# Token stage of a language model block: feature map argument made once per head, and another order within a turn

### What is the reference?

```python
# token stage, per batch of 2048 tokens: h = embedding of the token, projected to 256 columns, times 16
h = tok_ref(x, emb_0..3, proj_0..3)
h = h + attn_ref(layernorm(h), Wq, Wk, Wv, Wo, fmq_w, fmq_b, fmk_w, fmk_b, rms_w)
h = h + ffn_ref(layernorm(h), ...)          # softmax attention over quarters of nested width

def hedgehog(x, w, b):                      # x: 8 heads x 32
    y = einsum("bhnd,ed->bhne", x, w) + b
    return concatenate([exp(y), exp(-y)], axis=-1)      # 64 features a head

def attn_ref(x, ...):
    q, k, v = split(x @ Wq.T), split(x @ Wk.T), split(x @ Wv.T)
    q, k = hedgehog(q, fmq_w, fmq_b) * 64 ** -0.5, hedgehog(k, fmk_w, fmk_b)
    # causal linear attention, by chunks; S is 64 x 32 a head
    attn = where(tril, qi @ ki.T, 0); o = attn @ vi + qi @ S; S = S + ki.T @ vi
    o = o * rsqrt(mean(o * o, -1) + 1e-5) * rms_w
    return o @ Wo.T
```

### What does the change do?

The argument y of the feature map is made once for each head: the prepared weights lose their negated half, and q and k need two products each instead of four. ScalarE writes exp(y) and exp(-y) from the same bank, by a scale and a bias of either sign. Four heads now lie in one tile of 128 partitions, 32 a head, with the two signs in two tiles. So a head's scores are two products of 32 rows, summed in PSUM, in the bank of its row group; the state is block-diagonal with 128 columns; the state's update is made of 16 products of 32 columns instead of 8 of 64, and is added by four operations instead of two. Scores, outputs, state update and outputs by token share four banks, and a chunk's scores wait for the outputs and the state of the one before. The statistics of both normalisations go through one chain of small operations; masking, rms and statistics stand at other places of a turn, h_sb has four buffers, and each engine's order is changed to match.

```diff
-        bank = [ctx.enter_context(nc.psum_tensor(f"tb{i}", [P, 512], F32)) for i in range(8)]
+        bank = [ctx.enter_context(nc.psum_tensor(f"tb{i}", [P, 512], F32)) for i in range(4)]
+        four = ctx.enter_context(nc.psum_tensor("four", [P, 4, 512], F32))
+        both_o_t = four[:, 0:2, 2 * P:3 * P]
+        state_ps = four[:, 2, 2 * P:3 * P]
+        by_tokens = four[:, 3, 2 * P:4 * P]
...
-        state = sb("state", [P, PAIRS, 2 * DH])
+        state = sb("state", [P, 4, P])
...
-                    for fm in (fm_q, fm_k):
-                        dve.tensor_scalar(fm[:, :, 1, :], fm[:, :, 0, :], -1.0, None, ALU.mult)\
-                            .then_inc(sem("negated"), 1)
                     dve.wait_ge(sem("by_head_loaded"), 12 * 16)
                     for b in (bq_feat, bk_feat):
-                        for r in (DH, 3 * DH):
-                            dve.tensor_scalar(b[r:r + DH, :], b[r:r + DH, :], -1.0, None, ALU.mult)
+                        dve.tensor_scalar(b[:, 1:2], b[:, 0:1], -1.0, None, ALU.mult)
...
-                    w = s_wq if j < PAIRS else s_wk
-                    cols = slice(j % PAIRS * P, j % PAIRS * P + P)
+                    w = s_wq if j < 2 else s_wk
+                    cols = slice(j % 2 * P, j % 2 * P + P)
...
                 def chunk_scores(n, c):
-                    par = n % 2
+                    b, e, par = n // E, n % E, n % 2
                     if c == 0:
-                        for j in range(2 * PAIRS):
+                        for j in range(4):
                             pe.wait_ge(*emptied("feature", n, j))
                     if n or c:
                         pe.wait_ge(sem("k_tok_ready"), 4 * n + c)
-                        pe.wait_ge(sem("attn_ready"), 8 * n + 2 * c)
+                        pe.wait_ge(sem("attn_ready"), 4 * n + c)
+                        pe.wait_ge(sem("o_ready"), 4 * n + c)
+                        pe.wait_ge(sem("state_ready"), 17 * b + 4 * e + c + (1 if e or c else 0))
                     cols = slice(c * P, c * P + P)
-                    for pair in range(PAIRS):
-                        mm = pe.transpose(bank[3][:, pair * P:pair * P + P], feat_k[:, par, pair, cols],
-                                          ident[:, :])
+                    for i in range(4):
+                        mm = pe.transpose(bank[3][:, i * P:i * P + P], feat_k[:, par, i, cols], ident[:, :])
                     mm.then_inc(sem("k_tok_done"), 1)
-                    for h in range(H):
-                        r = slice(64 * (h % 2), 64 * (h % 2) + 64)
-                        mm = pe.matmul(bank[4 + h % 2][:, (h // 2) * P:(h // 2) * P + P],
-                                       feat_k[r, par, h // 2, cols], feat_q[r, par, h // 2, cols],
-                                       start=True, stop=True)
-                        if h >= H - 2:
-                            mm.then_inc(sem("attn_done"), 1)
+                    for m in range(2):
+                        for sign in range(2):
+                            for i in range(4):
+                                r = slice(DH * i, DH * i + DH)
+                                mm = pe.matmul(four[:, i, m * P:m * P + P], feat_k[r, par, 2 * m + sign, cols],
+                                               feat_q[r, par, 2 * m + sign, cols],
+                                               start=(sign == 0), stop=(sign == 1))
+                    mm.then_inc(sem("attn_done"), 1)
                 def chunk_outputs(n, c):
                     b, e, par = n // E, n % E, n % 2
                     if c == 0:
                         for half in range(2):
                             pe.wait_ge(*emptied("v", n, half))
-                    if n or c:
-                        pe.wait_ge(sem("o_ready"), 4 * n + c)
-                    pe.wait_ge(sem("attn_ready"), 8 * n + 2 * c + 2)
+                    pe.wait_ge(sem("attn_ready"), 4 * n + c + 1)
                     pe.wait_ge(sem("k_tok_ready"), 4 * n + c + 1)
                     pe.wait_ge(sem("state_ready"), 17 * b + 4 * e + c + 1)
                     for m in range(KD):
-                        out = bank[6][:, m * P:m * P + P]
-                        for i in range(2):
-                            pe.matmul(out[64 * i:64 * i + 64, :], state[:, 2 * m + i, :],
-                                      feat_q[:, par, 2 * m + i, c * P:c * P + P], start=True, stop=False)
+                        out = both_o_t[:, m, :]
+                        for sign in range(2):
+                            pe.matmul(out[:, :], state[:, 2 * m + sign, :],
+                                      feat_q[:, par, 2 * m + sign, c * P:c * P + P], start=(sign == 0), stop=False)
                         for i in range(4):
                             h = 4 * m + i
                             mm = pe.matmul(out[DH * i:DH * i + DH, :], v_sb[:, par, c, h * DH:h * DH + DH],
-                                           attn_t[:, (h % 2) * 4 + h // 2, :], start=False, stop=True)
+                                           attn_t[:, h, :], start=False, stop=True)
                     mm.then_inc(sem("o_t_done"), 1)
-                    for pair in range(PAIRS):
-                        for i in range(2):
-                            h = 2 * pair + i
-                            mm = pe.matmul(bank[7][64 * i:64 * i + 64, pair * DH:pair * DH + DH],
-                                           k_tok[:, c % 2, 64 * h:64 * h + 64],
-                                           v_sb[:, par, c, h * DH:h * DH + DH], start=True, stop=True)
+                    for m in range(2):
+                        for sign in range(2):
+                            for i in range(4):
+                                h, at = 4 * m + i, 2 * m + sign
+                                mm = pe.matmul(state_ps[DH * i:DH * i + DH, at * DH:at * DH + DH],
+                                               k_tok[:, c % 2, at * P + DH * i:at * P + DH * i + DH],
+                                               v_sb[:, par, c, h * DH:h * DH + DH], start=True, stop=True)
                     mm.then_inc(sem("state_done"), 1)
...
                     if now:
                         chunk_scores(n, 0)
+                    if far:
+                        embeddings(n + 2)
                     if new:
                         feature(n + 1, 0)
-                    if old:
-                        attn_normed(n - 1)
                     if now:
                         chunk_outputs(n, 0)
                     if far:
-                        embeddings(n + 2)
+                        tokens_in(n + 2, [0])
                     if now:
                         chunk_tokens(n, 0)
+                    if old:
+                        attn_normed(n - 1)
+                    if now:
                         chunk_scores(n, 1)
-                    if old:
-                        attn_out(n - 1)
                     if far:
-                        tokens_in(n + 2)
+                        tokens_in(n + 2, [1])
                     if now:
                         chunk_outputs(n, 1)
+                    if old:
+                        attn_out(n - 1, 0)
+                    if now:
+                        chunk_tokens(n, 1)
+                    if old:
+                        attn_out(n - 1, 1)
+                    if now:
+                        chunk_scores(n, 2)
                     if new:
                         feature(n + 1, 1)
-                    if now:
-                        chunk_tokens(n, 1)
-                        chunk_scores(n, 2)
+                        feature(n + 1, 2)
+                    if now:
+                        chunk_outputs(n, 2)
                     if new:
-                        feature(n + 1, 2)
+                        attn_values(n + 1, [0])
+                    if now:
+                        chunk_tokens(n, 2)
+                    if new:
                         feature(n + 1, 3)
                     if now:
-                        chunk_outputs(n, 2)
+                        chunk_scores(n, 3)
                     if old:
                         second_normed(n - 1)
                     if new:
-                        feature(n + 1, 4)
-                    if now:
-                        chunk_tokens(n, 2)
-                        chunk_scores(n, 3)
-                    if new:
-                        feature(n + 1, 5)
+                        attn_values(n + 1, [1])
                     if now:
                         chunk_outputs(n, 3)
                     if old:
-                        for j in QK[(n - 1) % E]:
+                        queries_keys(n - 1, 0)
+                    if now:
+                        chunk_tokens(n, 3)
+                    if old:
+                        for j in QK[(n - 1) % E][1:]:
                             queries_keys(n - 1, j)
-                    if now:
-                        chunk_tokens(n, 3)
-                    if new:
```

(166 more changed lines are left out.)

196 lines of the change are left out of this document (85 added, 111 removed).

### Where does the old version spend its time?

How to read it: one execution, slowest core, us unless ns; L and a number is a source line. 1 busy time by engine, 2 the same in 40 slices (tenths; PEclk the granted TensorE clock), 3 DMA queues, 4 the chain that set the end, 5 groups by cost and what they waited for, 6 DMA issues and landing times.

```text
span 1739.5 us, 30422 instructions
## 1 busy us (share of the span) xinstructions
PE 1634.6 (94%) x11520; PEld 1068.1 (61%) x11520; DVE 1233.1 (71%) x2988; ACT 907.2 (52%) x1778; POOL 1001.5 (58%) x562
## 2 busy tenths in 40 slices
PE   3699999999999999997499999999999999999997
PEld 3578777888878777875345555555555555555542
DVE  3467777777777777665398888788887887778830
ACT  2344454545445554442106666666665666656664
POOL 6744444433333330100307888978889788886986
PEclk8899999999999999997559999999999999989999
DMA  4213322333333332222454758648686486758342
GB/s 86 33 22 90 76 62 60 65 78 76 76 76 84 76 76 62 62 72 63 117 127 85 180 130 185 130 93 188 135 180 124 94 191 140 174 102 183 89 98 67
DMA packets 102656, 178.45 MB, mean 103 GB/s; under 512 B 29084, under 2 KB 63952, under 8 KB 91600
## 3 DMA queue, kind: packets, MB, share of 16 engines
q0 software_dynamic: 17712, 73.03, 23.0%
q1 hardware_dynamic: 83264, 102.66, 22.3%
q10 hardware_dynamic: 1536, 0.82, 0.3%
HBM read 66.37 MB, written 47.97 MB: 66 GB/s over the span
## 4 chain that ended last, share of the span: by engine, by line
PE 47%; DVE 2%; ACT 1%; DMA 0%; issue 0%; POOLq 0%; ACTq 0%; DVEq 0%
PE ab L1419 15%; PE ab L1365 14%; PE ab L1334 13%; DVE part_max L1568 2%; PE ab L1393 2%; PE ab L1377 2%; PE ab L1348 1%; ACT probs L1492 1%; PE ab L1341 0%; DMA qs<-scr_lo 0%; DVE res L1605 0%; POOLq L1209 0%; ACTq L1500 0%; DVE wide L1584 0%; DVE inv_rows L1590 0%
## 5 line engine op out<-in xcount | busy, mean ns | idle before, releaser
L1568 DVE TENSOR_REDUCE part_max<-ab 128x1 f32<-128x512 f32 x960 | 594.3, 681 | 130.4 <-PE ab L1334 128.2
L1492 ACT ACTIVATE probs<-ab 128x512 f32<-128x512 f32 x960 | 499.6, 602 | 289.3 <-PE ab L1419 285.0
L1542 POOL TENSOR_TENSOR prob_sum<-prob_sum,probs 128x2048 f32<-128x2048 f32 x118 | 549.1, 4653 | 52.0 <-ACT probs L1492 31.8
L122 POOL DMA_INDIRECT emb<-in_emb,idx_blk x256 | 246.5, 963 | 337.5 <-PE tb L445 232.4
L1334 PE MATMUL ab<-ks,qs 96*128 96x512 f32 x960 | 405.8, 436 | 13.9 <-DMA qs<-scr_lo 11.7
L1419 PE MATMUL ab<-qs,ks 98*128 98x512 f32 x960 | 406.9, 430 | 5.0 <-ACT probs L1492 5.0
L1419 PEld LDWEIGHTS ab<-qs,ks 98*128 98x128 f32 x960 | 182.4, 192 | 225.6 <-ACT probs L1492 119.7
L1365 PE MATMUL ab<-probs,vs 128*32 128x512 f32 x1920 | 258.1, 610 | 0.0
L1334 PEld LDWEIGHTS ab<-ks,qs 96*128 96x128 f32 x960 | 191.7, 200 | 75.2 <-DVE part_max L1568 30.4
L379 POOL TENSOR_SCALAR resid<-h,res_scale,shift 128x256 f32<-128x256 f32 x64 | 40.3, 640 | 195.4 <-DVE shift L874 194.8
L1542 POOL TENSOR_TENSOR prob_sum<-probs 128x2048 f32<-128x2048 f32 x15 | 68.6, 4576 | 67.1 <-ACT probs L1492 67.0
(11 more groups left out here) (186 smaller groups left out, 2853.5 us busy)
## 6 DMA issues: line engine op xcount, KB each, us to landing
probs<-probs POOLq DMA_DIRECT2D x59, 1024.0 KB, 7.0
ks<-scr_hi SPq DMA_DIRECT2D x70, 256.0 KB, 6.6
scr_hi<-hi SPq DMA_DIRECT2D x52, 256.0 KB, 3.4
scr_lo<-lo SPq DMA_DIRECT2D x52, 256.0 KB, 3.7
ks<-scr_lo SPq DMA_DIRECT2D x35, 256.0 KB, 6.2
vs<-scr_v SPq DMA_DIRECT2D x35, 256.0 KB, 7.5
scr_v<-v SPq DMA_DIRECT2D x16, 512.0 KB, 3.8
qs<-scr_hi SPq DMA_DIRECT2D x112, 64.0 KB, 7.1
```

The costliest lines, as they stand in the source:

```text
L122: pool.indirect_dma_start(emb[:, par, tile, ECOL[i]:ECOL[i + 1]], None, tables[i], bass.IndirectOffsetOnAxis(ap=idx_blk[:, par, i, tile:ti ...
L1492: act.activation(probs[:, kt % RING, j * 512:j * 512 + 512], score_bank[i % 3][:, :], ACT.Exp, scale=SCALE).then_inc(sem("unit_emptied"), 1)
L1542: pool.tensor_tensor(acc, other, probs[:, kt % RING, :], ALU.add)\
L1568: dve.tensor_reduce(part_max[:, r % 2, qt, j:j + 1], max_bank[i % 3][:, :], AX.X, ALU.max)\
```

### How fast was the old version?

| | |
|---|---|
| median of three runs | 1740.23 us |
| profiled execution, its own time | 1742.02 us |
| span of that execution | 1739.5 us |
| TensorE busy in the span | 1634.6 us, 94% |
| VectorE | 1233.1 us, 71% |
| ScalarE | 907.2 us, 52% |
| GpSimd | 1001.5 us, 58% |

### Faster or slower?

The kernel now needs 3.0% less time.

The changed kernel takes 1689.03 us (median of four runs, 1682.56 to 1695.18), the kernel before 1741.72 us: a ratio of 0.9699, 95% interval 0.9643 to 0.9755. It is 3% faster: 53 us where 19 were forecast, at the fast end of the range. The profiled execution took 1694.56 us, its span is 1692.8 us.

The account below looks back on a forecast made before the run. TensorE was taken to bound each of sixteen turns: -5.8 us for removed products and +4.7 for small ones gave about -1.1 a turn, -18 us in sixteen, plus 1 or 2 us of setup: 1721 us, range 1688 to 1756.

Parts of the forecast that it names:

- TensorE sets the pace, and removed products count in full: Token stage: TensorE is busy 206.70 of 210 us; removing four of eight feature products saves about 5.8 us a turn.
- The small products of the heads: TensorE, per chunk of 128 tokens: scores +0.3, state updates +0.6, state product +0.3; together +1.2 us, 4.7 us a turn.
- Gaps stay at 0.7 us a turn: Next chunk's scores also wait for previous state and output in four shared banks; other products between keep gaps near 0.7 us.
- VectorE is worth only the small gaps: A microsecond off VectorE is worth only small gaps; two more state additions (2.3 us a turn) about cancel one lost chain.
- The slower side, scores kept at 0.068 us: Scores of 32 rows keep 0.068 us per instruction: +1.1 instead of +0.3 a chunk, +2 us a turn, 1773 us.

### Why was the prediction wrong in size?

The main cause of the 53 us is that TensorE makes four feature products fewer in each of sixteen blocks, in a kernel whose order of the turn does not lose that time again. With the products given back, the changed kernel took 1773.5 us against 1689.0: they are worth 84.5 us there. With as much left out of the products of the kernel before, and nothing else changed, it took 1715.9 us against 1742: 26 us. The rest of the change (layout, banks, order and the merged chain of statistics together) costs 31 us with all products made, and gains 27 with half of them.

- **TensorE sets the pace, and removed products count in full: half right.** I put 5.8 us a turn on them. In the new order they are worth 5.3 (84.5 / 16). In the old order they had been what TensorE did while VectorE masked scores; without them its gaps grew from 10.6 to 58.9 us in fifteen turns, and sparing VectorE 31 us of statistics there changed nothing: it waited 28 us longer for TensorE instead. The prediction counted on the new order only to keep the gaps small, and not as what lets the removed products count.
- **The small products of the heads: mis-sized, the step that failed.** I priced each instruction at the nearest rate seen, 0.04 us for scores and 0.037 for updates, and got +1.2 us a chunk of 128 tokens, 4.7 a turn. Measured over all 64 chunks: scores 75.0 to 80.1 us, updates 42.9 to 30.8, state product 56.8 to 86.1: +22.3 us, +0.35 a chunk, 1.4 a turn. Most of the miss is the update, +0.6 us a chunk forecast and -0.2 measured; the scores were put at +0.3 and cost +0.1, the state product at +0.3 and cost +0.5. The 3.3 us a turn are 53 us in sixteen turns, more than the whole miss; a smaller worth of the removed products (8 us) and new gaps (17 us) went the other way. What fits these numbers is the count of instructions in one group (a row group is the 32 or 64 partitions that a product reads, a column group those that it writes). The scores had 8 in each of two row groups and have 8 in each of four: 1.1 us both times. The updates had 8 in each of two column groups and have 8, narrower, in each of four: 0.59 us became 0.41. The state product had 2 in each of two column groups and has 4 of full width: 0.37 became 0.54 to 0.65. The changed kernel goes from group to group in rotation; with the same score and update instructions put in sequence, all of one group and then all of the next, it took 1832 us, 143 more. The Trainium skill says in "TensorEngine Tiling (Array Packing)", Key Properties, that tiles work independently and can load weights and multiply in parallel; the traces agree, with 0.034 us a score instruction in rotation and 0.086 in sequence. For the scores the PSUM bank changes with the row group, and the two were not tried apart; the updates use one bank, and went from 0.013 to 0.025 us.
- **Gaps stay at 0.7 us a turn: missed.** They are 1.8 (27.6 / 15). In 11.3 of the 27.6 us the first feature product of a turn waits for VectorE, which has yet to take the lower part of the embeddings (what rounding leaves) out of the PSUM bank that this product needs. The new gaps took back 17 us.
- **VectorE is worth only the small gaps: wrong in the changed kernel.** I saw the added state additions and the spared chain about cancel (506.5 us busy before, 495.9 after), and took them for indifferent. With the statistics in two chains again the changed kernel took 1752.5 us, 63 more than with one, for 3.4 us more of VectorE a turn: more than the whole gain. The chain stands between the third and the fourth masking of a turn, where TensorE's next scores wait for the state behind it; with the state put ahead of the two chains it was 1827.7 us, since VectorE then waited for TensorE first (100.1 us in fifteen turns and not 32.6). So the merged chain is a condition of the gain in this order.
- **The slower side, scores kept at 0.068 us:** did not come; they take half of that. (Its 1773 us also lay outside the range given.)

The sum by what was measured: -5.3 for the products, +1.4 for the small ones, +1.1 for the gaps, -2.8 us a turn, 45 in sixteen, and 3.7 us of setup: 49 of the 53 us. The last 4 are not accounted for, and they are less than the 12.6 us by which the executions of the changed kernel differ among themselves. The order and the layout of heads were not tried apart: how much of the gaps of the changed kernel is due to the four shared banks, and whether moving the masking and the rms alone would have freed the old order, stays open.

### What carries over to other kernels?

Price small products that use a part of the rows or columns by the longest run of instructions in one row or column group, and rotate the groups; here splitting eight products of 64 rows into sixteen of 32 then cost almost nothing (75.0 us before, 80.1 after). Before work is taken off the pacing engine, list what it filled: if a removed product stood between a result handed to another engine and its return, the time comes back as a wait unless other work is put there. And an engine at 75% of a turn can still own a stretch of it: count what it does between two hand-overs, not in the whole turn.

### What did the runs show of the hardware?

- The state update's instructions of 32 columns took 0.013 us each in rotation through four column groups, a third of the 0.037 of the 64-column ones in two before, and 0.025 in sequence (0.80 us / 32, from start to start as the others).
- Where VectorE made TensorE wait more, the granted clock was lower too: over the fifteen turns the same TensorE instructions were busy 624.3 us with 27.6 us of gaps at a mean granted clock of 0.98, 646.7 us with 73.8 us at 0.95, and 686.0 us with 98.6 us at 0.88. But the clock did not follow the gaps' sum alone: the removal in the old order had 58.9 us of gaps at 0.98.
